# The FP4 feed-forward of a fused two-layer block, re-ordered: gate products a tile ahead, four rounding buffers, other clock products

**Profile.** One profiled execution on the slowest core, in us unless ns is written; L12 is line 12 of the kernel. 1 busy time (PEld: TensorE's weight loads), 2 busy tenths in 40 slices (PEclk: granted clock), 3 DMA queues, 4 the chain that ended last, 5 costly groups with the idle time before them and its releaser, 6 DMA issues.

```text
span 181.1 us, 3312 instructions
## 1 busy us (share of the span) xinstructions
PE 158.5 (88%) x1021; PEld 110.8 (61%) x1021; DVE 132.0 (73%) x455; ACT 87.5 (48%) x218; POOL 67.5 (37%) x75
## 2 busy tenths in 40 slices
PE   7999999999999899999999298898869758859784
PEld 5754777767748798999994145642225234336653
DVE  0684488989878488884829844547989787968982
ACT  3027876686735333334300813231896537456651
POOL 0224464002104777777704300000002453759670
PEclk9999999999999999999999858999999978999999
DMA  6999600000205877787140000000000000000112
GB/s 181 381 349 322 175 0 2 5 0 0 116 0 157 244 197 217 197 191 209 43 132 2 2 0 0 4 0 0 2 0 0 0 4 2 0 0 0 29 29 58
DMA packets 8656, 14.71 MB, mean 81 GB/s; under 512 B 944, under 2 KB 4144, under 8 KB 8512
## 3 DMA queue, kind: packets, MB, share of 16 engines
q1 hardware_dynamic: 7696, 12.44, 22.7%
q0 software_dynamic: 800, 1.64, 3.3%
q10 hardware_dynamic: 144, 0.43, 0.8%
HBM read 12.15 MB, written 2.36 MB: 80 GB/s over the span
## 4 chain that ended last, share of the span: by engine, by line
PE 54%; DVE 23%; ACT 6%; DMA 6%; issue 5%; POOL 4%; SPq 0%; DVEq 0%; ACTq 0%; POOLq 0%
PE bank L647 8%; PE bank L834 6%; PE bank L845 6%; PE bank L718 4%; PE bank L1022 3%; PE bank L694 3%; PE bank L1002 2%; DVE st L1080 2%; DMA xs<-in_x 2%; DVE hmax L1509 2%; DMA h1T<-y_tokens 2%; PE bank L745 2%; PE bank L736 2%; PE bank L708 2%; PE bank L818 2%
## 5 line engine op out<-in xcount | busy, mean ns | idle before, releaser
L647 PE MATMUL bank<-ph 128*128 128x512 f16 x139 | 37.0, 394 | 1.3 <-DVE xup L1139 0.9
L301 POOL TENSOR_TENSOR rs<-ve,mhalf 128x4 f32<-128x4 f32 x8 | 8.3, 1031 | 62.3 <-DVE ve L1087 62.2
L647 PEld LDWEIGHTS bank<-ph 128*128 128x128 f16 x139 | 13.5, 103 | 14.9 <-issue 2.8
L318 POOL DMA_INDIRECT xg<-x_tokens,idx x13 | 13.6, 1046 | 14.1 <-DVE idx L1283 10.4
L845 PE MATMUL bank<-w,hT 128*128 x120 | 16.2, 278 | 1.0 <-issue 1.0
L834 PE MATMUL bank<-xgT,w1t 128*128 128x128 f32 x120 | 16.2, 278 | 0.0
L845 PEld LDWEIGHTS bank<-w,hT 128*128 128x128 f32 x120 | 14.6, 191 | 1.5 <-issue 1.5
L834 PEld LDWEIGHTS bank<-xgT,w1t 128*128 128x128 f32 x120 | 14.6, 192 | 0.1
L331 POOL DMA_INDIRECT y_tokens<-xg,tok_of x12 | 12.6, 1049 | 3.7 <-issue 3.1
L1312 DVE TENSOR_SCALAR hT<-bank,w1t 128x128 f32<-128x128 f32 x30 | 9.1, 345 | 6.3 <-PE bank L834 6.3
L386 ACT ACTIVATE xgT<-bank 128x128 f32<-128x128 f32 x15 | 4.2, 277 | 19.4 <-PE bank L826 16.7
(11 more groups left out here) (284 smaller groups left out, 372.6 us busy)
## 6 DMA issues: line engine op xcount, KB each, us to landing
w1t<-in_moe_w1x SPq DMA_DIRECT2D x15, 322.0 KB, 4.1
pl<-in_pk_l SPq DMA_DIRECT2D x1, 1284.5 KB, 8.8
pf<-in_pk_f SPq DMA_DIRECT2D x1, 560.0 KB, 9.6
xs<-in_x SPq DMA_DIRECT2D x2, 256.0 KB, 4.4
y_tokens<-blank SPq DMA_DIRECT2D x1, 512.0 KB, 10.7
x_tokens<-xn SPq DMA_DIRECT2D x2, 256.0 KB, 2.0
h1T<-y_tokens SPq DMA_DIRECT2D x2, 256.0 KB, 3.4
pa<-in_pk_a ACTq DMA_DIRECT2D x1, 420.0 KB, 3.5
```

Of the source, the lines that this page charges most:

```text
L318: nc.gpsimd.indirect_dma_start(out=xg[:, t, :], out_offset=None, in_=x_tokens, in_offset=bass.IndirectOffsetOnAxis(ap=idx[:, t:t + 1], axi ...
L647: nc.tensor.matmul(bank[k][:].rearrange("p (a b) -> p a b", b=P), HF("ones"), HF("ones").unsqueeze(1).broadcast_to([P, 4, P]), start=True, ...
```

**Old kernel.**

| | before |
|---|---|
| median of 3 runs | 182.51 us (180.69 to 183.54) |
| profiled execution | 182.94 us, span 181.1 us |
| TensorE busy | 158.5 us (88%) |
| VectorE busy | 132.0 us (73%) |
| ScalarE busy | 87.5 us (48%) |
| GpSimd busy | 67.5 us (37%) |
| chain that ended last | PE 54%, DVE 23%, ACT 6%, DMA 6%, issue 5% |
| mean granted TensorE clock | 0.972 of full speed |

**Task.**

```python
# layer 0: x += tanh(g) * cross_attention(layernorm(x)); x += tanh(g) * moe(layernorm(x))
# layer 1, first half: x += tanh(g) * bitnet_cross_attention(layernorm(x))
def fp4_quant_dequant(x):                       # blocks of 16 on the last dim
    scale = max(max(abs(xb)) / 6.0, 1e-12)
    idx = searchsorted(_MID, abs(xb / scale))
    return _GRID[idx] * sign(xb) * scale        # grid 0, .5, 1, 1.5, 2, 3, 4, 6
def fp4_linear(x, w):
    return fp4_quant_dequant(x) @ fp4_quant_dequant(w).T
# layer 1, second half (H = 128, I = 352):
h = silu(fp4_linear(x, w_gate)) * fp4_linear(x, w_up)
x = x0 + tanh(g_ffn[1]) * fp4_linear(h, w_down) # x is layernorm(x0)
```

**Change tried.** The sum and the difference of rounding now add the constant step in the same instruction, as a scalar operand (fp4_up, fp4_down), where they run on VectorE: for part 0 of x, for tile 0 and for the whole of tile 7. There the square is made on VectorE too, for part 0 and tile 7, and the value that results has the other sign, so that its scale is negative. GpSimd keeps tiles 1 to 6. The buffers of hv, its square, the step and the rounded value are four. The scale hsl lies in PSUM. The gate product of a tile is issued one tile ahead of its up product, and its silu ahead of the square of an earlier tile. The counts and places of keep_clock change in layer 1. Some semaphores are merged, and one register load moves ahead of its waits. Cut:

```diff
-        hv, hsq = (a[:].rearrange("p k h m -> p k (h m)")[:, :, 0:I4] for a in (sd, kbd))
-        hsl, hup, hinv = (sb(n, [P, 4, HB]) for n in ("hsl", "hup", "hinv"))
+        w2_flat = w2[:].rearrange("p e c d -> p (e c d)")
+        hv, hsq = ([w2_flat[:, (4 * n + k) * I4:(4 * n + k + 1) * I4] for k in range(4)] for n in range(2))
+        hd = [a[:, k].rearrange("p h m -> p (h m)")[:, 0:I4] for a in (sd, kbd) for k in range(2)]
+        hup, hinv = (sb(n, [P, 4, HB]) for n in ("hup", "hinv"))
+
+        def hsl(t):
+
+            at = IC * P + t // 2 % 2 * HB
+            return bank[4 + t % 2][:, at:at + HB]
+
         spare = w1t[:, FC * B:SLOT_TILES].rearrange("p t n -> p (t n)")
-        hd, hr, hq4 = (spare[:, 2 * I4 * n:2 * I4 * (n + 1)].rearrange("p (k n) -> p k n", k=2) for n in range(3))
+        hr = [spare[:, I4 * k:I4 * (k + 1)] for k in range(4)]
+        hq4 = spare[:, 4 * I4:6 * I4].rearrange("p (k n) -> p k n", k=2)
...
-            for t in range(1, T):
-                k = t % 2
-                cols = slice(I4 // 2 if t == T - 1 else 0, I4)
-                pool.wait_ge(s["hd_ready"], t + 1)
-                if t >= 2:
-                    pool.wait_ge(s["hq4_ready"], t - 1)
-                nc.gpsimd.tensor_tensor(hr[:, k, cols], hv[:, k, cols], hd[:, k, cols], ALU.add).then_inc(s["pool_chain"], 1)
+            for t in range(1, T - 1):
+                k = t % 4
+                pool.wait_ge(s["hd_ready"], t)
+                if t >= 4:
+                    pool.wait_ge(s["hq4_ready"], t - 3)
+                nc.gpsimd.tensor_tensor(hr[k], hv[k], hd[k], ALU.add).then_inc(s["pool_chain"], 1)
                 pool.wait_ge(s["pool_chain"], X_POOL[3] + 4 + t)
-                nc.gpsimd.tensor_tensor(hr[:, k, cols], hr[:, k, cols], hd[:, k, cols], ALU.subtract).then_inc(s["hr_ready"], 1)
+                nc.gpsimd.tensor_tensor(hr[k], hr[k], hd[k], ALU.subtract).then_inc(s["hr_ready"], 1)
...
             for i in range(T + 2):
-                if i < T:
-                    act.wait_ge(s["hv_ready"], i + 1)
-                    if i >= 2:
-                        act.wait_ge(s["hd_ready"], i - 1)
-                    fp4_square(hsq[:, i % 2, :], hv[:, i % 2, :]).then_inc(s["hsq_ready"], 1)
-                if i == 1:
-                    evac_xq(2)
                 if i + 2 < T:
                     hidden_silu(i + 2)
-                if i < T:
+                if i < T - 1:
+                    act.wait_ge(s["hv_ready"], i + 1)
+                    if i >= 5:
+                        act.wait_ge(s["hd_ready"], i - 4)
+                    fp4_square(hsq[i % 4], hv[i % 4]).then_inc(s["hsq_ready"], 1)
+                if 1 <= i < T - 1:
                     act.wait_ge(s["hsq_ready"], i + 1)
-                    if i >= 3:
-                        act.wait_ge(s["hr_ready"], i - 2)
-                    fp4_step(hd[:, i % 2, :], hsq[:, i % 2, :]).then_inc(s["hd_ready"], 1)
-                if i == 1:
-                    evac_xq(3)
+                    if i >= 5:
+                        act.wait_ge(s["hr_ready"], i - 4)
+                    fp4_step(hd[i % 4], hsq[i % 4]).then_inc(s["hd_ready"], 1)
+                if i in (1, 2):
+                    evac_xq(i + 1)
...
             keep_clock(6, 0)
             pe.wait_ge(s["x2_ready"], X2_DVE + HT)
+            keep_clock(10, 0)
+            pe.wait_ge(s["x2_ready"], X2_DVE + T)
             keep_clock(6, 0)
-            pe.wait_ge(s["x2_ready"], X2_DVE + T)
             transpose_half(2, 2, 0)
+            keep_clock(5, 0)
             gmax(4, P, am[:, 3:4], 7)
             transpose_half(2, 2, 1)
-            keep_clock(8, 6)
+            keep_clock(5, 6)
             for b in range(B):
                 pe.wait_ge(s["text_q"], b + 1)
                 nc.tensor.matmul(bank[4 + b][:], Q("txt"), half(tq, b), start=True, stop=True).then_inc(s["text_psum"], 1)
+            keep_clock(2, 6)
...
-            keep_clock(7, 3)
+            keep_clock(9, 3)
...
-            keep_clock(5, 6)
+            keep_clock(8, 6)
...
                     if n >= 4:
+                        if n >= 5:
+                            keep_clock(1, 6)
                         pe.wait_ge(s["f1_ready"], n - 3)
...
-            keep_clock(9, 6)
+            keep_clock(13, 6)
...
-            def gate_up(t):
-                k = t % 2
+            def gate(t):
                 pe.wait_ge(s["xqT_ready"], [p for p in range(len(X_PARTS)) if t in range(*X_PARTS[p])][0] + 1)
                 if t >= 2:
-                    pe.wait_ge(s["h4_ready"], t - 1)
-                nc.tensor.matmul(bank[2 * k][:, 0:I4], tok(xqT, t), wgT[:], start=True, stop=True).then_inc(s["gu_psum"], 1)
+                    pe.wait_ge(s["silu_ready"], t - 1)
+                nc.tensor.matmul(bank[2 * (t % 2)][:, 0:I4], tok(xqT, t), wgT[:], start=True, stop=True).then_inc(s["gate_psum"], 1)
+
+            def up(t):
                 if t >= 2:
                     pe.wait_ge(s["hv_ready"], t - 1)
-                nc.tensor.matmul(bank[2 * k + 1][:, 0:I4], tok(xqT, t), wuT[:], start=True, stop=True).then_inc(s["gu_psum"], 1)
+                nc.tensor.matmul(bank[2 * (t % 2) + 1][:, 0:I4], tok(xqT, t), wuT[:], start=True, stop=True).then_inc(s["up_psum"], 1)
 
             pe.wait_ge(s["x3_ready"], B)
-            for ready in ("xup_ready", "xv_ready", "xd_ready"):
-                keep_clock(5, 7)
-                pe.wait_ge(s[ready], 1)
-            keep_clock(3, 7)
+            keep_clock(9, 7)
+            pe.wait_ge(s["xup_ready"], 1)
+            keep_clock(5, 7)
+            pe.wait_ge(s["xv_ready"], 1)
+            keep_clock(8, 7)
...
-            gate_up(0)
+            gate(0)
+            up(0)
             transpose_xq(1)
-            gate_up(1)
+            gate(1)
+            up(1)
+            gate(2)
             for i in range(T + 1):
-                if i == 2:
-                    transpose_xq(2)
                 if i + 2 < T:
-                    gate_up(i + 2)
+                    if i != 1 and i + 3 < T:
+                        gate(i + 3)
+                    up(i + 2)
+                    if i < 2:
+                        keep_clock(3, 7)
+                    if i == 1:
+                        transpose_xq(2)
+                        gate(4)
                     if i == 2:
                         transpose_xq(3)
-                    if i < 2:
-                        keep_clock(3, 4)
...
+            def fp4_square(dst, src):
+                return v.scalar_tensor_tensor(out=dst, in0=src, scalar=STEP_V2 * 2.0 ** 22, in1=src, op0=ALU.mult, op1=ALU.mult)
+
+            def fp4_up(dst, square, src):
+
+                return v.scalar_tensor_tensor(out=dst, in0=square, scalar=STEP_0 * 2.0 ** 22, in1=src, op0=ALU.add, op1=ALU.add)
+
+            def fp4_down(dst, square, src):
+
+                return v.scalar_tensor_tensor(out=dst, in0=square, scalar=STEP_0 * 2.0 ** 22, in1=src, op0=ALU.add, op1=ALU.subtract)
+
+            def fp4_negative_scale(scl, mxv):
+                return v.tensor_scalar(scl, mxv, -1.0 / 6.0, -1e-12, ALU.mult, ALU.min)
...
+                if b == 0:
+                    fp4_negative_scale(xsl[:, 0:XB // 2], xam[:, 0:XB // 2]).then_inc(s["xsl_ready"], 1)
...
             dve.wait_ge(s["xinv_ready"], 1)
             fp4_x_over_scales(0)
+            dve.wait_ge(s["xv_ready"], 1)
+            squared = mark(fp4_square(part(xd, 0), part(xv, 0)))
             ln_var(3, 1)
+            dve.wait_ge(s["dve_chain"], squared)
+            up = mark(fp4_up(part(xab, 0), part(xd, 0), part(xv, 0)))
             negative_means(1)
-            dve.wait_ge(s["xsl_ready"], 1)
-            up = fp4_x_up(0)
-            down = fp4_x_down(0, up)
-            fp4_x_codes(0, down)
+            dve.wait_ge(s["dve_chain"], up)
+            down = mark(fp4_down(part(xab, 0), part(xd, 0), part(xab, 0)))
+            dve.wait_ge(s["xsl_ready"], 2)
+            dve.wait_ge(s["dve_chain"], down)
+            v.tensor_tensor(blocks(part(xq, 0)), blocks(part(xab, 0)), spread(part_scales(xsl, 0), BLK),
+                            ALU.mult).then_inc(s["xq_ready"], 1)
...
-            def hidden_round(t, n):
-
-                dve.wait_ge(s["hd_ready"], t + 1)
-                if t >= 2:
-                    dve.wait_ge(s["hq4_ready"], t - 1)
-                link(v.tensor_tensor(hr[:, t % 2, 0:n], hv[:, t % 2, 0:n], hd[:, t % 2, 0:n], ALU.add))
-                link(v.tensor_tensor(hr[:, t % 2, 0:n], hr[:, t % 2, 0:n], hd[:, t % 2, 0:n], ALU.subtract))
+            def hidden_round(t):
+
+                dve.wait_ge(s["hsq_ready"], t + 1)
+                link(fp4_up(hr[t % 4], hsq[t % 4], hv[t % 4]))
+                link(fp4_down(hr[t % 4], hsq[t % 4], hr[t % 4]))
...
-                if i == 2:
-                    hidden_round(0, I4)
-                    hidden_fp4(0)
-                if i == 5:
-                    add_down(0)
                 dve.wait_ge(s["dve_chain"], largest_done)
```

(86 more changed lines are left out.)

**Effect.** Change in run time: -3.3%.

| | before | after |
|---|---|---|
| median | 182.47 us (180.69 to 183.54, 4 runs) | 175.75 us (175.44 to 176.27, 4 runs) |
| ratio | | 0.967, 95% interval 0.963 to 0.971 |
| profiled execution | 182.94 us, span 181.1 us | 175.58 us, span 173.8 us |
| TensorE, VectorE busy | 158.5, 132.0 us | 161.2, 132.3 us |
| keep_clock products | 139, 37.0 us | 169, 42.7 us |

What follows compares the result with a forecast made beforehand. It took the last 40 us as bound by a loop between engines, mostly VectorE, with two low-clock stretches ahead. Savings of 2.5 - 0.7 + 2.2 + 2.0 + 0.3 = 6.3 us gave 176.3 us, range 173.0 to 179.8 us.

Steps and rivals of the forecast that it cites:

- The clock at 105 us: Around 105 us: more products ahead of the wait and five, not eight, behind the transposes keep TensorE's clock up, saving 2.5 us.
- the discount: Around 105 us: 0.7 us taken off the 2.5 us saved, for the chance that TensorE's clock falls all the same.
- The start of the last stage: Where the hidden loop starts: a shorter wait for part 0 lets gate and up products run at full clock, 1.2 us.
- Rounding part 0 on VectorE alone: Where the hidden loop starts: no ScalarE hops and no 0.92 us VectorE operations beside GpSimd, 1.0 us saved.
- The hidden loop: Over eight tiles: earlier gates, earlier silu, four buffers and the scale in PSUM cut part of VectorE's waits, 2 us.
- The last tile: At the last tile: full-width rounding on VectorE but no ScalarE or GpSimd hops, 0.3 us saved.
- The way to the other side: Added products delay real work in TensorE's queue, the clock falls, VectorE fully limits the loop: about 182.5 us; slower had 0.03.
- the second fall: Low TensorE clock where the hidden loop starts; two gate and two up products slowed, 1.2 us to be saved.

**Why the prediction was right, and where it missed.**

The forecast was 176.3 us (its terms, taken from 182.51 us, give 176.2); 175.75 us was measured. The main cause of the outcome is that waits and slow stretches on the critical chain went, not work: VectorE is busy for 132.3 us after and was for 132.0 us before. The largest single piece is the idle-time products and TensorE's clock around 105 us, 2.54 us of the 7.28 us between the two traces. The loop of the last stage gave 2.50 us and the rounding of part 0 1.13 us. The last 1.14 us, a second stretch of low clock, belong to the profiled execution of the kernel before and not to most of its runs.

- **The clock at 105 us was to give 2.5 us, discounted by 0.7 us in case it fell anyway.** It gave 2.54 us, and the discount was not needed. With the new idle-time products alone the kernel before needed 2.94 us for this stretch in place of 5.48 us; with the old ones put back into the kernel after it needed 5.41 us. TensorE was busy for 0.85 us of the four from 100 to 104 us before, and for 3.48 us after. Half of the gain needs no clock: with only three idle-time products taken from the queue ahead of the text product, and nothing else changed, the stretch took 4.21 us at a clock of 0.50 in its one trace. Of the other half, too, about 1.1 us (an estimate) is time that the text product spent behind the five products that were left, so it was the queue on the chain that made the low clock dear. The products took 426 ns at the lower level (3.41 us for eight) and 215 ns at the upper (0.86 us for four). The Trainium skill, "TensorE: Matmul & The Clock Gate", section "Wait — 56ns, not 53.3ns?", gives 426.7 ns for 512 columns while the array runs at 1.2 GHz and 215.7 ns at 2.4 GHz; the trace agrees.
- **The start of the last stage was to gain 1.2 us by the clock. This step failed as a gain of the change.** Between the two profiled executions the time from the first transposes to the first product fell from 3.80 to 2.66 us, as forecast. But the step took one execution for the rule. In two executions of the kernel before with other idle-time products, one with three fewer near 105 us and one with all the new ones, TensorE also idled for about 1.5 us ahead of the transposes, went on at full clock, and needed 2.53 or 2.54 us. Of 19 later runs of the kernel before, 2 had a mean granted clock of 0.972, as the profiled one had; the others had 0.981 or more. They have no traces, so where their clock fell is inferred from the mean alone. So this fall costs some executions about 1.6 us (1.27 us in this stretch and 0.29 us in the loop) and most nothing, and the change's products cannot be given the credit for its absence. Whether the shorter wait for part 0 makes falls rarer stays open: the kernel after had a mean clock of 0.998 or more in all four runs, the same kernel with part 0 rounded through ScalarE 0.989 and 0.990 in two of four, and with the old order of gate, silu and transposes 0.99 in three of four.
- **Rounding part 0 on VectorE alone was to save 1.0 us.** The stretch fell by 1.13 us. With part 0 sent through ScalarE again in the kernel after, it rose by 1.12 us, but from the first landmark to the last addition the time rose by only 0.68 us, as 0.29 us came back in the loop and 0.13 us between the transposes and the first product.
- **The hidden loop was to gain 2.0 us.** It gained 2.50 us between the two traces, and 2.21 us against the two executions of the kernel before in which the clock did not fall ahead of it (21.51 us). VectorE became very nearly its full limit: 17.56 us busy of 20 us before (152 to 172 us), 17.57 us of 18 us after (147 to 165 us). With the old order of gate products, silu and transposes put back the loop took 1.81 us more, and with the scale in SBUF 1.53 us more. Together that is more than the gain; a likely reason, not tested, is that each repairs what VectorE would wait for or be slowed by when the other is missing. The reason named for the order, gates ahead and silu first over eight tiles, was only half right: nearly all of the time lay in a single silu held behind the copy of transposed x, a wait of 1.60 us. What four buffers gave in place of two was not isolated.
- **The last tile was to gain 0.3 us. This step failed.** From the last division to the last addition it took 6.59 us before and after. The hops are gone, but VectorE's square of tile 7 ran into an operation of GpSimd:

```profile
165.65 0.93 POOL L385 TENSOR_TENSOR w1t<-w1t,kbd 128x352 f32<-128x352 f32 x1
165.72 1.24 DVE L1571 SCALAR_TENSOR_TENSOR w<-w 128x352 f32<-128x352 f32 x1
```

With the scale kept in SBUF the same square, with GpSimd idle, took 0.51 us. So without the collision the stretch would have taken about 5.9 us (an estimate, 6.59 less 0.73), and the forecast gain would have been there. VectorE's additions are now over the full width, too, where half was on GpSimd. No run isolates either.
- **The way to the other side was that added products stand ahead of real work, the clock falls anyway and VectorE becomes the full limit of the loop.** The products did not stand in the way at 105 us: the text product started as soon as its input was there, and the clock stayed up. VectorE did become the limit, at a shorter time of the loop.

That the forecast came within 0.6 us is in part luck, as errors cancel: 0.7 us of discount and 0.2 to 0.5 us in the loop too low, 0.3 us at the end and nearly all of 1.2 us for the second fall too high. The sum came out at 6.3 us, where the medians moved by 6.7 us with 4 runs of the kernel before and by 5.9 us with 12 later ones. Against executions without the second fall the traces give 5.7 us (2.54, 1.12 and 2.21 us, less 0.13 us between the first transposes and the first product).

**What to carry to other kernels.**

Look for idle-time products on the chain itself: there they cost their full length, and at a low clock twice that (0.86 us for four at 2.4 GHz, 3.41 us for eight at 1.2 GHz), so put them ahead of the wait that they bridge and few behind it. When an in-order engine is nearly full, first ask which of its inputs stands behind unrelated work in another engine's queue; one silu behind one copy cost 1.6 us, and the same order cost nothing where VectorE was nearly full. An operand that is read beside a busy GpSimd may be cheaper in PSUM: here it saved 1.35 us in all. And before a gain is forecast from a stretch of low clock in one profile, look at the mean clock of several runs.

**What the runs showed of the hardware.**

- VectorE's multiplication of 128 x 352 float32 values with both inputs in SBUF took 0.51 us with GpSimd idle and up to 1.14 us beside a GpSimd operation; with one input in PSUM it took 0.51 or 0.52 us in all eight cases of the kernel after, GpSimd busy or not. The Trainium skill, "GPSIMD Engine Reference", section "Key points", says that GpSimd shares its SBUF interfaces with VectorE and contends with instructions that have two SBUF inputs; the runs agree.
- Read from the traces, in which GpSimd's spans are rough, the two engines took turns. With the scale in SBUF four of the eight multiplications were long (0.80 to 1.14 us), and each ended 0.38 or 0.39 us behind the end of a GpSimd operation that had begun before it. Where VectorE began first, by 0.06 us, its multiplication took 0.51 us and GpSimd's operation 1.24 in place of 0.93 us. The square of tile 7 fits: 1.24 us, ending 0.38 us behind GpSimd.
- The granted clock does not fall at the same place in every execution. In one execution of the kernel before, TensorE idled for 1.53 us ahead of the transposes and ran the gate products behind them at 1.2 GHz; in the run with the new idle-time products it idled for 1.54 us and ran them at 2.4 GHz. What tells the two apart stays open.
- The maximum that ends the second layer norm, the first landmark, came at 103.34 to 105.97 us in the profiled executions, though what lies ahead of it differs by idle-time products alone. A scatter to memory there took 2.26 us in the kernel before and 4.01 us in the execution whose maximum came at 105.97 us. Times of single executions should be compared from a landmark behind it.
